# Four moves in the order of work: a gate product joined to its up half, routing ahead of the attention output, the token product in mid block 2, one row load issued first

### What does this kernel compute?

```python
def attention(x, Wq, bq, Wk, bk, Wv, bv, Wo, bo):          # 16 heads of 16
    q, k, v = (einsum('bld,ed->ble', x, W) + b for W, b in ...)
    phi_q, phi_k = elu(q) + 1, elu(k) + 1
    kv_sum = cumsum(phi_k * v, axis=1)
    context = phi_q * kv_sum * SCALE
    return einsum('bld,ed->ble', context, Wo) + bo

def moe(x, router_w, w1, w2, w_gate, w_up, w_down):       # x: 2048 x 256
    top_logits, top_indices = top_k(x @ router_w, 2)
    scores = softmax(top_logits)
    # each token through its 2 experts (w1: 256 x 1024, w2: 512 x 256)
    expert_e = lambda t: (silu(g) * u) @ w2[e]   # g, u = split(t @ w1[e])
    combined = sum of scores * expert outputs
    shared = silu(x @ w_gate) * (x @ w_up) @ w_down        # inner size 1024
    return combined + shared

x = x + attention(layernorm(x), ...)
x = x + moe(layernorm(x), ...)
```

### What was edited?

In the order of TensorE's work, batch 1's first gate product moves from ahead of batch 3's key projection to just ahead of its up half; in batches 4 and 5 the routing product stands ahead of the attention output, as it already does in batches 6 and 7; and `spread_ends`, the product that hands the first and last token of each block to all partitions, moves from the end of block 1 to the middle of block 2. On the DMA queue of SyncE, `load_rows(17)` is issued ahead of `turn_low(13)` (13 is `MIXED[-1]`, and `NX` is 4).

```diff
--- before.py
+++ after.py
@@ -480,11 +480,13 @@
             save(B - 2)
             save(B - 1)
             for b in range(NBLK):
+                if b == MIXED[-1]:
+                    load_rows(b + NX)
                 if b < NS:
                     turn_low(b)
                 if b + NX - 1 in MIXED:
                     load_rows(b + NX - 1, 1)
-                if b + NX < NBLK:
+                if b + NX < NBLK and b != MIXED[-1]:
                     load_rows(b + NX)
 
             sp.wait_ge(S["out_saved"], 16 * B)
@@ -910,15 +912,13 @@
                                           lambda k: x1[:, k, :], lambda k: x1[:, KC + k, :], KC)
                     ins.then_inc(S[done], 1)
 
-            def attend_out(i, route_ahead=None):
+            def attend_out(i):
 
                 pe.wait_ge(S["cxh_done"], i - WHOLE + 1)
                 pe.wait_ge(S["x1_done"], i)
                 wh, wl = att_w(wa_h, 3), att_w(wa_l, 3)
                 for s, (a, w) in enumerate(((cx_h, wh), (cx_h, wl), (cx_l, wh))):
                     if s == 2:
-                        if route_ahead is not None:
-                            route(route_ahead)
                         pe.wait_ge(S["cxl_done"], i - WHOLE + 1)
                     for t in range(TB):
                         for k in range(KC):
@@ -993,13 +993,11 @@
                                     stop=k == 1, skip_group_check=True)
                 ins.then_inc(S["rank_ps"], 1)
 
-            def gate_up(i, f, parts=(0, 1)):
+            def gate_up(i, f):
 
                 n = NP * i + f
                 x2 = xT2[i % 3]
                 for m, done, free, used in ((0, "g_ps", "sg_done", "rk_done"), (1, "u_ps", "a_done", "kv_done")):
-                    if m not in parts:
-                        continue
                     dst = gate_up_banks(i, f)[m]
                     if n == 0:
                         pe.wait_ge(S[used], KC * 2)
@@ -1089,13 +1087,12 @@
             gate_up(0, 3)
             route(1)
             down(0, 2)
-            gate_up(1, 0, (0,))
             project(3, "k")
             attend_whole(2)
             project(3, "qv")
             ranks(1)
             down(0, 3)
-            gate_up(1, 0, (1,))
+            gate_up(1, 0)
             gate_up(1, 1)
             down(1, 0)
             route(2)
@@ -1111,11 +1108,8 @@
                 down(j - 1, 3)
                 gate_up(j, 0)
                 gate_up(j, 1)
-                if i > 5:
-                    route(i - 1)
-                    attend_out(i)
-                else:
-                    attend_out(i, i - 1)
+                route(i - 1)
+                attend_out(i)
                 down(j, 0)
                 gate_up(j, 2)
                 ranks(i - 1)
@@ -1322,6 +1316,8 @@
                 else:
                     if b >= 1:
                         expert_up(b, 0)
+                    if b == 2:
+                        spread_ends()
                     if b >= 1 and not turned_late(b):
                         turn_high(b - 1)
                     expert_up(b, 1)
@@ -1329,8 +1325,6 @@
                     turn_high(b - 1)
                 if b >= 2:
                     expert_down(b - 2)
-                if b == 1:
-                    spread_ends()
                 load_expert(b + 1)
             for b in range(NS, NBLK):
                 pair_up(b, 0)
```

### What did one profiled run look like?

How to read it: one execution, slowest core, us unless ns; L and a number is a source line. 1 busy time by engine, 2 the same in 40 slices (tenths; PEclk the granted TensorE clock), 3 DMA queues, 4 the chain that set the end, 5 groups by cost and what they waited for, 6 DMA issues and landing times.

```text
span 345.4 us, 9507 instructions
## 1 busy us (share of the span) xinstructions
PE 331.1 (96%) x3104; PEld 275.7 (80%) x3104; DVE 236.7 (69%) x593; ACT 203.4 (59%) x370; POOL 203.0 (59%) x305
## 2 busy tenths in 40 slices
PE   7999998999999999999999899999999999999991
PEld 6779887888888898888988466666678888888880
DVE  4999989799889888787788755655553344433440
ACT  3679949696897977947527444544453334443340
POOL 4777566686885768747673743354453354346444
PEclk9999999999999999999999999999999999999998
DMA  6992151555684566625885346857966156544635
GB/s 194 392 356 51 24 134 27 134 150 186 141 240 92 138 192 136 194 83 157 243 258 153 76 99 83 106 76 87 104 98 74 35 66 88 63 63 62 63 37 58
DMA packets 65279, 43.31 MB, mean 125 GB/s; under 512 B 49104, under 2 KB 60368, under 8 KB 64848
## 3 DMA queue, kind: packets, MB, share of 16 engines
q1 hardware_dynamic: 51152, 32.19, 37.2%
q0 software_dynamic: 9392, 10.44, 19.2%
q10 hardware_dynamic: 4688, 0.07, 1.2%
HBM read 19.09 MB, written 12.90 MB: 93 GB/s over the span
## 4 chain that ended last, share of the span: by engine, by line
PE 81%; POOL 5%; issue 3%; DVE 3%; DMA 3%; SPq 2%; ACT 2%; POOLq 1%; DVEq 0%
PE bG L249 15%; PE bU L249 15%; PE bD L1057 9%; PE bG L1187 5%; PE bU L1187 5%; PE bV L1285 4%; PE bQ L1285 3%; PE bV L1208 3%; PE bQ L1208 3%; PE bV L249 3%; PE bQ L249 3%; PE bK L249 2%; PE bT L925 2%; PE bK L1164 1%; PE bT L945 1%
## 5 line engine op out<-in xcount | busy, mean ns | idle before, releaser
L1807 DVE SCALAR_TENSOR_TENSOR ab<-bU,sg 128x512 f32<-128x512 f32 (+1 forms) x63 | 43.2, 686 | 56.2 <-PE bU L249 39.5
L848 POOL DMA_INDIRECT out_y<-xs,dst_row x31 | 48.9, 1578 | 52.2 <-DVE dst_row L2171 26.7
L1442 ACT ACTIVATE sg<-bG 128x512 f32<-128x512 f32 x64 | 37.8, 590 | 43.7 <-PE bG L249 25.7
L609 POOL DMA_INDIRECT x_rows<-rows,slot_u x32 | 42.3, 1322 | 14.3 <-issue 14.3
L1607 ACT ACTIVATE ws_h<-ab 128x512 f16<-128x512 f32 (+1 forms) x35 | 21.8, 622 | 38.8 <-DVE ab L1807 38.5
L2138 DVE TENSOR_TENSOR ws_h<-ab,ws_h 128x512 f16<-128x512 f32 (+1 forms) x35 | 24.0, 685 | 20.3 <-ACT ws_h L1607 20.3
L1449 ACT ACTIVATE ah<-ab 128x512 f16<-128x512 f32 x32 | 20.1, 628 | 29.0 <-DVE ab L1807 28.8
L249 PE MATMUL bG<-work,we 128*128 128x256 f16 x240 | 29.5, 273 | 0.2 <-issue 0.2
L249 PE MATMUL bU<-work,we 128*128 128x256 f16 x240 | 29.5, 273 | 0.0
L249 PEld LDWEIGHTS bG<-work,we 128*128 x240 | 23.3, 98 | 3.3 <-issue 0.5
L249 PE MATMUL bG<-xT,ws_h 128*128 128x256 f16 x144 | 24.5, 273 | 1.2 <-ACT sg L1442 1.2
(11 more groups left out here) (379 smaller groups left out, 882.4 us busy)
## 6 DMA issues: line engine op xcount, KB each, us to landing
stage<-in_w_expert SPq DMA_DIRECT2D x24, 512.0 KB, 4.9
we<-in_w_shared SPq DMA_DIRECT2D x3, 1024.0 KB, 11.9
out_y<-xs SPq DMA_DIRECT2D x8, 256.0 KB, 2.5
xs<-bo POOLq DMA_DIRECT2D x7, 256.0 KB, 4.8
xs<-in_x SPq DMA_DIRECT2D x1, 1280.0 KB, 17.6
x_rows<-we SPq DMA_DIRECT2D x9, 134.0 KB
xs<-in_x SPq DMA_DIRECT2D x3, 256.0 KB, 4.1
work<-x_rows SPq DMA_TRANSPOSE x40, 3.4
```

The source lines that it names most:

```text
L609: pool.indirect_dma_start(xrows, bass.IndirectOffsetOnAxis(ap=slot_u[q][:, k, t:t + 1], axis=0), rows2[q][:, t, :].bitcast(U16), None).the ...
L848: pool.indirect_dma_start(out_rows, bass.IndirectOffsetOnAxis(ap=dst_row[:, b:b + 1], axis=0), ya[b % NY], None, bounds_check=NT * P - 1, ...
L1442: act.activation(sg[q][:, 0:m], src[:, 0:m], ACT.Silu, scale=1.0 / WS).then_inc(S["sg_done"], 1)
L1807: dve.scalar_tensor_tensor(out=ab[q][:, 0:m], in0=src[:, 0:m], scalar=1.0 / WS, in1=sg[q][:, 0:m], op0=ALU.mult, op1=ALU.mult).then_inc(S[ ...
```

### How fast was the old version?

| | |
|---|---|
| time, median of 3 runs | 347.97 us (346.77 to 348.02) |
| profiled execution: its own time | 347.06 us |
| its span in the trace | 345.4 us |
| granted TensorE clock, mean | 0.996 |
| PE busy | 331.1 us (96%) |
| PE weight load busy | 275.7 us (80%) |
| DVE busy | 236.7 us (69%) |
| ACT busy | 203.4 us (59%) |
| POOL busy | 203.0 us (59%) |

### What was predicted before the run?

TensorE, busy for 96% of the span, was taken to bound the kernel. Terms of 1.1 + 0.4 + 1.1 + 0.1 = 2.7 us, less some for returning waits, gave 2.4 us off 347.97 us: 345.6 us, range 344.3 to 347.3 us.

### Did it help?

New time over old: 0.9978, so close to no change.

Over 20 runs each the changed kernel takes 346.45 us (345.54 to 347.74) and the kernel before 347.23 us (346.67 to 348.81): a ratio of 0.9978, 95% interval 0.9969 to 0.9987, so 0.8 us less, with 0.45 to 1.1 us by the interval. 2.4 us had been forecast. The profiled execution of the changed kernel has a span of 345.4 us, as the one of before.

What follows compares the result with a forecast made beforehand.

Steps and rivals of the forecast that it cites:

- The token product: Ahead of the experts' block 2: TensorE's idle times of 0.43 and 0.67 us around this product both go, 1.1 us off.
- The 0.67 us behind the token product: TensorE's idle time after the 0.43 us wait for GpSimd: taken for the expert's register load, exposed behind the stalled queue.
- Batch 1: Gate product leaves its early place: key product, attention output and query product come about 1.3 us sooner; 1.1 us off.
- Given back further on: Some of the gain may come back as waits on GpSimd or on transfers; forecast 2.4 us from a 2.7 us sum.
- The routing: Batches 4 and 5: routing product fills the 0.23 us wait for the context's high half, twice; 0.4 us counted.
- Block 17's rows: Ahead of the first paired product: at most the 0.2 us wait there goes; 0.1 us counted.
- TensorE does bound the kernel: Whole kernel: TensorE is busy for 96% of the span, so the change is worth the idle times it closes.
- the routing plan between the batches and the experts: Between batch 7 and the experts: this chain starts from TensorE's own routing product, so it moves along; no size given.
- The slower way that the prediction feared: Block 13's later transpose and VectorE's later token copy each cost TensorE a microsecond or more, batch 1's gain lost: 350.0 us.

### Why was the prediction wrong?

The prediction added up four closed waits of TensorE: 1.1 us in batch 1, 0.4 us at the routing product, 1.1 us at the token product, 0.1 us at block 17's rows, less a little, and forecast 2.4 us. The waits that it named did close, all four. The kernel gained 0.8 us (ratio 0.9978, 0.9969 to 0.9987). **The main cause is that behind the closed waits stood other dates that TensorE's order doesn't move. In the largest case this was the landing of a DMA transpose: TensorE reached block 2 1.45 us sooner and then stood 1.13 us for it.** The step that failed in all the larger terms is the one from idle time to gain: the prediction took each idle time that closes for time won, named no later date that TensorE would meet, and set only 0.3 us aside for waits further on.

- **The token product (forecast 1.1 us, measured nothing that can be told from zero).** The prediction held that both idle times around this product, 0.43 us ahead of it and 0.67 us behind it, would go, and counted them as gain. They did go, and block 2 started 1.45 us sooner. But the last third of block 0's down product needs the transposed low halves, and had to stand 1.13 us for them, and block 3's gate product 0.25 us more. In the trace before, that third began at about 202.24 us (the product started at 201.37 us, and 8 of its 12 matmuls take 0.109 us each), and the transpose, issued at 197.60 us, had landed at 200.35 us: 1.9 us to spare. In the changed kernel the third was due at about 200.8 us. A landing 2.75 us after the issue, as before, would still have been in time by 0.4 us; it came 4.40 us after it, at 202.06 us. With the token product's move alone the ratio was 0.9990 (0.9974 to 1.0007), and the landing came 4.44 us after the issue. That TensorE's wait for this transpose took the gain back is shown: with two stores that take 0.92 us to issue put behind it in SyncE's queue, in place of in front, it landed 2.43 us after its issue, the wait vanished, the stretch from block 1 to block 3 took 7.66 in place of 8.69 us, and the ratio to before fell from 0.9978 to 0.9959.
- **Why the landing came later is not shown.** The two traces with the stores in front and the token product in its old place have 2.75 and 2.76 us, the two with the token product moved 4.40 and 4.44 us, and the two with the stores behind 2.43 and 2.41 us. One candidate is in the traces: a load of 16 KB of instructions through the DMA engines. In the kernel before it began at 200.27 us, when the transpose was all but through; in the changed kernel it ran from 200.07 to 201.03 us, and one part of the transpose landed 1.54 us behind the 15 others; with the token product's move alone it began at 199.32 us, and all 16 parts were late. No run moved this load by itself.
- **The 0.67 us behind the token product, on nothing visible.** The prediction took it for a register load exposed behind the stalled queue. It appears where the token product waits (0.67 us before, 0.63 us with the batch 1 move alone) and is gone where it does not. That the load of the register stands in this gap is an inference, as no row names it. The Trainium skill's "Perfetto Trace Analysis", section "Sequencer Loop", has the sequencer reading instructions in turn: engine instructions are pushed into a queue, where they wait, and control instructions are started in microcode. No run here shows which of them filled the gap.
- **Batch 1 (forecast 1.1 us, measured 0.66 us alone, ratio 0.9981, 0.9970 to 0.9991).** The prediction held that without the first gate product the key product, the attention output and the query product behind it would all come about 1.3 us sooner, by that product's length; this step failed. The gate product was filling a wait: without it the key product of batch 3 stood 0.78 us for its transposed rows. SyncE had issued their two transposes from 43.43 us on, right behind two others that took it 2.60 us, and the last landed at 47.46 us. In the trace before, the rows had landed at 47.00 us, 0.43 us ahead of the key product, so that was all the slack there was. The product came 0.36 us sooner, and so did the attention output and the query product. And a second date stood close behind: the attention output that follows needs a context that VectorE finished at 48.50 us in the changed kernel, 0.33 us ahead of that product's start, so with the rows in time it could have come 0.7 us sooner, not 1.3. The other half of the gain was not in the forecast, so that part of the number is luck: batch 2's routing product lost its 0.51 us wait for transposed rows. Their second transpose was issued 0.36 us sooner, as all that hangs on the key product, and landed about 2.6 us after its issue in place of 3.1 us; why it landed faster is not known.
- **Given back further on.** The prediction warned that some of the gain might "come back as waits on GpSimd or on transfers". That happened here too: at batch 5's key product, 0.1 to 0.4 us of batch 1's gain went in the four profiled executions with the batch 1 move. In the trace before, its transposed rows had landed at 93.37 us, only 0.08 us ahead of the product.
- **The routing (forecast 0.4 us, measured 0.0 us).** The prediction counted on the routing product filling the wait for the context's high half, 0.23 us in each of batches 4 and 5, and took off 0.1 us because the low half might be just late. That doubt was the fact, and in full size. Ahead of the attention output the routing product fills the 0.23 us wait for the context's high half, but it no longer covers the time that VectorE needs for the low half. The changed kernel's timeline of weight loads shows it:

```profile
82.14 0.33 PEld L925 LDWEIGHTS bT<-wa_h,cx_h 128*128 128x128 f16 x4
82.48 0.42 PEld L925 LDWEIGHTS bT<-wa_l,cx_h 128*128 128x128 f16 x4
83.30 0.33 PEld L925 LDWEIGHTS bT<-wa_h,cx_l 128*128 128x128 f16 x4 [0.40 <-DVE cx_l L1783]
```

  From batch 4's key product to the down product that follows its attention output it is 12.49 us before and after; in batch 5, from the end of the key product, 11.19 and 11.15 us. No run timed this move by itself. Here a short product moved from one wait to the one beside it won nothing. The list of PE's waits does not have this one, since by PE's rows the matmuls before run until 83.19 us and the next starts at 83.31 us; the row of the weight load has 0.40 us.
- **Block 17's rows (forecast 0.1 us, measured none).** The 0.2 us ahead of the first paired product was in the profiled execution of before, but not in those of two kernels that keep the old order of these rows: with the batch 1 move alone and with the token product's alone, the paired blocks also start without a wait, and 0.30 us are won there. One execution's gap was taken for the kernel's.
- **What held.** TensorE does bound the kernel: what it had won by the first paired block it still had at its last product, within 0.06 us in all five changed kernels. And the routing plan between the batches and the experts moved along, as expected: the changed kernel was 0.38 us ahead in batch 5 and 0.42 us ahead at block 1. The slower way that the prediction feared, block 13's low halves transposed too late, did not show: from block 4 to block 15 the changed kernel keeps its distance to before within 0.01 us.

### What carries over to other kernels?

A wait that closes is worth the distance to the next date that the same engine meets, not its own length: for each operand that is used in the few microseconds behind a gap, take the moment that its producer issued it plus its time to landing, and count only the slack to its use. Take the time to landing from more than one trace: for the transpose that mattered here it was 2.4 to 4.4 us in six, and with a landing after the 2.75 us of the trace before, TensorE would not have stood for it. DMA queues are the first place to look, since their order stays as it was written when the engine's order moves. The Trainium skill's "DMA: Bandwidth & Descriptors", section "Rules for kernel authors", says to issue a DMA early and wait for it late. Here two stores ahead of a transpose in the queue, 0.92 us to issue, cost some 0.7 us of the kernel, by the two ratios to before. And before a product is taken out of a gap, ask whether it was the filling of a wait.

### What did the runs show of the hardware that was not expected?

- A transpose of 128 x 512 f16 by DMA took SyncE's queue about 1.2 us to issue. From the start of the issue to its landing, block 0's took 2.41 to 4.44 us in the six traces; in the slow one of the changed kernel, 15 of the 16 parts had landed after 2.86 us. The Trainium skill's "DMA: Bandwidth & Descriptors", section "Anatomy of one DMA — SWDGE (gpsimd) path", puts a fixed cost of about 2.0 us on a DMA that GpSimd issues, ahead of the time for moving the data; this one, issued by SyncE, took 2.4 us at the least, data and all.
- Issuing transfers costs the engine that issues: two small loads of row data held ScalarE for 2.41 us (issues of 0.59 and 0.68 us, with 1.14 us between them), and its next activation stood 3.04 us. A single one a little later took 0.37 us.
- Before anything that the change touches, executions of nearly the same kernels already lie up to 1.7 us apart. A single pair of traces can't show a gain of a microsecond by its spans, but the stretches between two products agree to about 0.1 us where no wait differs.
